# A gated delta-rule layer with a binary-weight MLP: norm sums by a moving operand in four column groups, the inverse block turned by VectorE, gates projected a chunk ahead

**Profiler page.** The page is one execution under the profiler, slowest core; times in us unless marked ns, Lnnn a source line. Parts: engine busy times, 40 slices in busy tenths (PEclk is TensorE's granted clock), DMA queues, the critical chain, the costliest instruction groups (busy, mean ns, idle before and its releaser), DMA issues.

```text
span 1990.0 us, 58780 instructions
## 1 busy us (share of the span) xinstructions
PE 1510.7 (76%) x24864; PEld 1165.4 (59%) x24864; DVE 902.7 (45%) x1749; ACT 760.4 (38%) x1130; POOL 1000.6 (50%) x1236
## 2 busy tenths in 40 slices
PE   3355588888878788787878788786878878886885
PEld 2242466757566466656656575665657565765675
DVE  6454444444444544453454445344454444444312
ACT  1333343434435344343524344442433444352332
POOL 3004765564564555465464547447355645646521
PEclk9756678777878887787888787787887778688978
DMA  7902303113130402203040210314031131303120
GB/s 160 92 3 45 75 24 73 31 24 69 31 79 25 86 25 43 55 20 80 24 85 25 71 28 20 78 27 83 24 76 31 21 70 31 78 25 61 25 40 6
DMA packets 230482, 97.93 MB, mean 49 GB/s; under 512 B 201792, under 2 KB 216384, under 8 KB 229952
## 3 DMA queue, kind: packets, MB, share of 16 engines
q1 hardware_dynamic: 230208, 93.99, 23.2%
HBM read 68.26 MB, written 25.70 MB: 47 GB/s over the span
## 4 chain that ended last, share of the span: by engine, by line
PE 59%; DVE 14%; issue 11%; DMA 6%; ACT 5%; SPq 4%; POOL 1%; DVEq 0%; ACTq 0%; POOLq 0%
PE pair L571 11%; PE conv_bank L563 5%; PE pair L637 5%; PE pair L598 5%; DVE cv L1144 4%; PE pair L579 4%; PE pair L704 3%; PE pair L687 3%; PE pair L624 3%; PE pair L742 3%; PE pair L723 3%; PE pair L660 3%; DMA turned_scratch<-turned 3%; DVE decay L1170 2%; PE pair L587 2%
## 5 line engine op out<-in xcount | busy, mean ns | idle before, releaser
L1144 DVE SCALAR_TENSOR_TENSOR cv<-conv_bank,conv_sb,cv 128x256 f32<-128x256 f32 x768 | 316.4, 476 | 187.7 <-ACT cv L888 187.6
L563 PE MATMUL conv_bank<-xc,w_qk_sb 128*128 128x268 f32 x512 | 175.3, 472 | 153.5 <-DVE cv L1144 148.8
L475 POOL TENSOR_TENSOR inverse<-inverse,outer 128x31 f32<-128x31 f32 (+15 forms) x496 | 271.9, 548 | 38.9
L473 POOL TENSOR_TENSOR outer<-blocks,inverse 128x31 f32<-128x31 f32 (+15 forms) x496 | 264.5, 533 | 52.9 <-DMA blocks<-blocks_scratch 16.8
L479 POOL TENSOR_TENSOR state<-state,cum 128x1024 f32<-128x1024 f32 x32 | 61.9, 1934 | 358.4 <-PE pair L660 358.4
L571 PE MATMUL pair<-w_v_sb,xc 128*64 128x512 f32 x1024 | 228.0, 598 | 0.0
L563 PEld LDWEIGHTS conv_bank<-xc,w_qk_sb 128*128 128x128 f32 x512 | 100.1, 216 | 206.1 <-DVE cv L1144 174.3
L449 POOL TENSOR_TENSOR qk<-qk,cum 128x1024 f32<-128x1024 f32 x64 | 168.9, 2658 | 17.1 <-issue 9.4
L439 POOL TENSOR_TENSOR diagw<-scan_start,w_tok 128x1024 f32<-128x1024 f32 x32 | 60.8, 1901 | 218.3 <-DVE decay L1170 102.0
L888 ACT ACTIVATE cv<-conv_bank,conv_sb 128x256 f32<-128x256 f32 x256 | 113.0, 474 | 130.7 <-PE conv_bank L563 112.4
L598 PE MATMUL pair<-ones,sq 64*64 64x1 f32 x4096 | 103.5, 221 | 66.1 <-issue 55.3
(11 more groups left out here) (138 smaller groups left out, 2726.7 us busy)
## 6 DMA issues: line engine op xcount, KB each, us to landing
decay<-decay_scratch SPq DMA_DIRECT2D x64, 256.0 KB, 4.9
cum<-cum_scratch SPq DMA_DIRECT2D x64, 256.0 KB, 3.9
blocks<-blocks_scratch SPq DMA_DIRECT2D x16, 512.0 KB, 6.6
inverse_scratch<-inverse SPq DMA_DIRECT2D x16, 512.0 KB, 6.0
V<-inverse_scratch SPq DMA_DIRECT2D x64, 128.0 KB, 3.8
blocks_scratch<-Lt_lo SPq DMA_DIRECT2D x32, 128.0 KB, 2.8
blocks_scratch<-Lt_hi SPq DMA_DIRECT2D x32, 128.0 KB, 3.3
turned_scratch<-turned SPq DMA_DIRECT2D x16, 256.0 KB, 6.9
```

Of the source, the lines that this page charges most:

```text
L473: link(tt(part, blocks[:, 0:r, r:r + 1].broadcast_to([LANES, r, w]), inverse[:, r:r + 1, r:BLK].broadcast_to([LANES, r, w]), ALU.mult), 2 * n)
L475: link(tt(inverse[:, 0:r, r:BLK], inverse[:, 0:r, r:BLK], part, ALU.subtract), 2 * n + 1)
L563: mm(bank_a[n % 2][:, 0:B * CW], w_qk_sb[:, 128 * n:128 * n + 128], xc[:, at.par, :, :].rearrange("p b t -> p (b t)"), start=True, stop=Tr ...
L1144: ins = stt(c4, bank_a[k][:, 0:B * CW].rearrange("p (b t) -> p b t", t=CW)[:, :, tap:tap + C], conv_sb[:, n, tap:tap + 1], c4, ALU.mult, A ...
```

**Starting point.**

| | before |
|---|---|
| time, median of 3 | 1984.13 us (1983.98 to 1985.87) |
| profiled execution, its own time | 1991.78 us |
| its span, first to last instruction | 1990.0 us |
| mean granted TensorE clock | 0.804 of 2.4 GHz |
| PE / weight load / DVE / ACT / POOL busy | 76% / 59% / 45% / 38% / 50% |
| chain that ended last, by engine | PE 59%, DVE 14%, issue 11%, DMA 6%, ACT 5%, SP queue 4% |
| one chunk in the steady state | 112.8 us (values of chunk c+1, pair 0, begin at 964.90 and at 1077.70) |

**Task.**

```
xn = layernorm(x);  q,k,v,z = split(xn @ W_in)            # 16 heads of 64
q,k,v = silu(depthwise_causal_conv4(q,k,v))
beta = sigmoid(xn @ W_b);  g = -exp(max(A_log,-2.3)) * softplus(xn @ W_a + dt_bias)
q = l2norm(q) / 8;  k = l2norm(k)
for t:                                                    # per sequence and head
    S = S * exp(g_t);  S += outer(k_t, (v_t - k_t S) * beta_t);  o_t = q_t S
y = norm_w * rmsnorm(o) * silu(z);   x = x + y @ W_o
h = layernorm(x); x = x + s2*(2relu(s1*(2relu(s0*[h,-h]@(+-1 k0)))@(+-1 k1)))@(+-1 k2)
```

**Patch.**

- The squares of a group of four q or k tiles go, for both pairs at once, into the convolution's buffer `cv`. They are the moving operand (512 columns); the weights are a selector of 128x32 with two columns of ones. Four matmuls write the four column groups of 32 of one PSUM bank, four groups of tiles accumulate into it. ScalarE copies the result (`nT`), and two transposes bring it to the layout by tokens. VectorE and ScalarE then treat both pairs in one step.
- `T11` is no longer made by ScalarE and fetched from DRAM: VectorE transposes the 32x32 blocks of V that are in place. SyncE's order changes: the inverse is stored and fetched first, and the Gram blocks of chunk c+1 are put between.
- silu(z) has a buffer for each pair. It is projected in the chunk before, beside that chunk's second `values`, and not at the start and the middle of its own.
- GpSimd multiplies by the gate earlier in its list and runs rounds 20 to 29 of the substitution in one piece; VectorE's scans, the Gram blocks and the MLP of the chunk's end are in another order.

The diff, cut:

```diff
 def pre_fills():
-    return [("N0", 0), ("N1", 0), ("KT0", 0), ("KT1", 0), ("G00", 0), ("G01", 0), ("G10", 0), ("G11", 0), ("V0", 0), ("V1", 0),
-            ("N0", 1), ("N1", 1), ("KT0", 1), ("KT1", 1), ("G00", 1), ("G01", 1), ("G10", 1), ("G11", 1)]
-
-
-
-CHUNK_FILLS = (("Zp0", 0), ("yT1", -1), ("Wo1", -1), ("M0", 0), ("KS0", 0), ("T0", 0), ("M1", 0), ("KS1", 0), ("T1", 0),
+    return [("NS", 0), ("NT", 0), ("KT0", 0), ("KT1", 0), ("G00", 0), ("G01", 0), ("G10", 0), ("G11", 0), ("V0", 0), ("V1", 0),
+            ("Zp0", 0), ("Zp1", 0), ("NS", 1), ("NT", 1), ("KT0", 1), ("KT1", 1), ("G00", 1), ("G01", 1), ("G10", 1), ("G11", 1)]
+
+
+
+CHUNK_FILLS = (("yT1", -1), ("Wo1", -1), ("M0", 0), ("KS0", 0), ("T0", 0), ("M1", 0), ("KS1", 0), ("T1", 0),
                ("x2T1", -1), ("Z0", 0), ("h01", -1), ("Z1", 0), ("h11", -1), ("O0", 0), ("S0", 0), ("ff1", -1),
-               ("O1", 0), ("S1", 0), ("V0", 1), ("N0", 2), ("Zp1", 0), ("yT0", 0), ("N1", 2),
-               ("KT0", 2), ("Wo0", 0), ("KT1", 2), ("V1", 1), ("G00", 2), ("G01", 2), ("x2T0", 0), ("G10", 2), ("h00", 0), ("G11", 2),
-               ("h10", 0), ("ff0", 0))
+               ("O1", 0), ("S1", 0), ("V0", 1), ("yT0", 0), ("NS", 2), ("NT", 2),
+               ("KT0", 2), ("Wo0", 0), ("KT1", 2), ("Zp0", 1), ("V1", 1), ("Zp1", 1), ("G00", 2), ("x2T0", 0), ("G01", 2), ("h00", 0),
+               ("G10", 2), ("h10", 0), ("G11", 2), ("ff0", 0))
...
         outer = sb("outer", 256)
-        turned = sb("turned", BLK, BLK)
         v = sb("v", NQ, H, HD)
-        zg = sb("zg", H, HD)
+        zg = sb("zg", NQ, H, HD)
...
-            def put_turned(at):
-                sp.wait_ge(turned_done, at.c + 1)
-                sp.dma_start(turned_dram.rearrange("b n s t -> (b n) s t"), turned[0:HD, :, :]).then_inc(inverse_out, 16)
-
             def get_inverse(at):
                 if not (isinstance(at.c, int) and at.c == 0):
                     sp.wait_ge(*is_full("Z1", step_on(at, -1)))
                     sp.sem_inc(settle_sp, 1)
-                sp.wait_ge(inverse_out, at.c * 32 + 32)
+                sp.wait_ge(inverse_out, at.c * 16 + 16)
                 for b in range(2):
-                    sp.dma_start(T11[QUAD(b, 0), :, :, :].rearrange("p q h t -> p (q h) t"), turned_dram[b].rearrange("n s t -> s n t")).then_inc(vt_in, 16)
                     for k in range(2):
                         sp.dma_start(V[QUAD(b, k), :, :, BLK * k:BLK * k + BLK].rearrange("p q h t -> p (q h) t"),
...
-                if nxt2:
-                    for q in range(NQ):
-                        sp.wait_ge(*is_empty(f"G{q}1", n1))
-                        load_decay(n2, q)
                 put_inverse(at)
                 if nxt:
+                    put_blocks(n1)
+                get_inverse(at)
+                if nxt:
                     get_blocks(n1)
-                put_turned(at)
-                get_inverse(at)
+                if nxt2:
+                    for q in range(NQ):
+                        load_decay(n2, q)
                 if prev:
...
                         load_x(step_on(at, 3))
-                    sp.wait_ge(*is_full("Zp1", at))
-                    load_xz(n1)
                 sp.wait_ge(*is_empty("Wo0", at))
                 load_residual(at, 1)
                 if nxt2:
-                    put_blocks(n2)
+                    sp.wait_ge(*is_full("Zp1", n1))
+                    load_xz(n2)
...
-            nc.gpsimd.memset(ones[:], 1.0).then_inc(consts_done, 1)
+            link(nc.gpsimd.memset(sel[:], 0.0))
+            for g in range(4):
+                for a in range(2):
+                    link(nc.gpsimd.memset(sel[BH(a), g, 2 * g + a:2 * g + a + 1], 1.0))
+            nc.gpsimd.sem_inc(consts_done, 1)
...
                 if nxt:
                     substitute(n1, 0, 20)
                 decay_state(at, 0)
+                gate(at, 0)
                 decay_state(at, 1)
-                gate(at, 0)
-                if nxt:
-                    substitute(n1, 20, 26)
                 gate(at, 1)
                 if nxt:
-                    substitute(n1, 26, 30)
+                    substitute(n1, 20, 30)
                 if nxt2:
...
-            def norms(at, q):
-                ps = halves(fill(f"N{q}", at))
+            def norm_sums(at):
+
+                ps = fill("NS", at)
                 for g in range(4):
-                    pe.wait_ge(sq_done, at.c * 8 + 4 * q + g + 1)
+                    pe.wait_ge(sq_done, at.c * 4 + g + 1)
                     settled()
-                    for k in range(4):
-                        for a in range(2):
-                            for b in range(2):
-                                last = mm(ps[BH(b), a, fours(g).start + k:fours(g).start + k + 1], sq[BH(a), g % 2, k, C * b:C * b + C], ones[BH(a), :],
-                                          start=True, stop=True)
-                    if g < 3:
+                    for j in range(4):
+                        last = mm(ps[32 * j:32 * j + 32, 0:B * C], sel[:, fours(g).start // 4, :], cv[:, 4 * (g % 2) + j, :],
+                                  start=(g == 0), stop=(g == 3), skip_group_check=True)
+                    if g < 2:
                         last.then_inc(sq_free, 1)
-                filled(f"N{q}", at, last)
+                filled("NS", at, last)
+
+            def norms_to_tokens(at):
+                pe.wait_ge(*is_empty("NS", at))
+                ps = fill("NT", at)
+                for q in range(NQ):
+                    last = turn(ps[:, 512 * q:512 * q + 128], nT[:, 128 * q:128 * q + 128], ident[:])
+                filled("NT", at, last)
...
-                gates(at, 0)
...
                 if nxt:
                     values(n1, 0)
-                if nxt2:
-                    norms(n2, 0)
-                gates(at, 1)
                 gated_T(at, 0)
                 if nxt2:
-                    norms(n2, 1)
+                    norm_sums(n2)
+                    norms_to_tokens(n2)
+                if nxt2:
                     keys_to_tokens(n2, 0)
                 out_project(at, 0)
                 if nxt2:
                     keys_to_tokens(n2, 1)
                 if nxt:
+                    gates(n1, 0)
                     values(n1, 1)
+                    gates(n1, 1)
                 if nxt2:
                     gram(n2, 0, 0)
+                normed_T(at, 0)
+                if nxt2:
                     gram(n2, 0, 1)
-                normed_T(at, 0)
+                layer0(at, 0)
                 if nxt2:
                     gram(n2, 1, 0)
-                layer0(at, 0)
+                layer1(at, 0)
                 if nxt2:
                     gram(n2, 1, 1)
-                layer1(at, 0)
                 layer2(at, 0)
...
-            def squares(at, q, lo=0, hi=4):
-                for g in range(lo, hi):
-                    act.wait_ge(silu_done, at.c * 4 + g + 1)
-                    if g < 2:
-                        if not (isinstance(at.c, int) and at.c * NQ + q == 0):
-                            pq, pat = (0, at) if q == 1 else (1, step_on(at, -1))
-                            act.wait_ge(*is_full(f"N{pq}", pat))
-                    else:
-                        act.wait_ge(sq_free, at.c * 6 + 3 * q + g - 1)
-                    go(sq[:, g % 2, :, :].rearrange("p n (b t) -> p n b t", t=C), qk[:, at.par, fours(g), 2 * q:2 * q + 2, :], ACT.Square).then_inc(sq_done, 1)
+            def squares(at):
+                act.wait_ge(silu_done, at.c * 4 + 4)
+                for g in range(4):
+                    if g >= 2:
+                        act.wait_ge(sq_free, at.c * 2 + g - 1)
+                    go(cv[:, 4 * (g % 2):4 * (g % 2) + 4, :], qk[:, at.par, fours(g), :, :].rearrange("p n b t -> p n (b t)"), ACT.Square).then_inc(sq_done, 1)
+
+            def norm_rows(at):
+                if not (isinstance(at.c, int) and at.c == 0):
+                    act.wait_ge(*is_full("NT", step_on(at, -1)))
+                evacuate("NS", at, nT[:], pair("NS", at)[:, 0:B * C])
...
-                act.wait_ge(gated, at.c * NQ + q)
-                evacuate(f"Zp{q}", at, flat(zg[:]), pair(f"Zp{q}", at)[:, :], ACT.Silu)
+                if not (isinstance(at.c, int) and at.c == 0):
+                    act.wait_ge(gated, at.c * NQ + q - 1)
+                evacuate(f"Zp{q}", at, flat(zg[:, q, :, :]), pair(f"Zp{q}", at)[:, :], ACT.Silu)
...
-            def turn_blocks(at):
-                act.wait_ge(subst, at.c * SUBST + SUBST)
-                act.wait_ge(inverse_out, at.c * 32)
-                go(turned[0:HD, :, :], inverse[0:HD, :, :].rearrange("p s t -> p t s"), ACT.Copy).then_inc(turned_done, 1)
-
...
                 if nxt2:
-                    squares(n2, 0)
+                    squares(n2)
                 if nxt:
                     values(n1, 0)
-                gates(at, 1)
-                if nxt2:
-                    squares(n2, 1)
                 gated_T(at, 0)
```

(168 more changed lines are left out.)

**Predicted.** TensorE was taken to set the pace, in chunks of 112.8 us; 3.5 + 3.7 + 1.5 + 2 = 10.7 us, less 3 for waits, gave 7.7 us a chunk, 116 us over 15 chunks: 1868 us, range 1825 to 1930.

**Outcome.** Run time went up by 1.3%.

The changed kernel took 2011.36 us (median of 4 runs, 2006.69 to 2020.41) against 1985.0 us: ratio 1.0133, 95% interval 1.01 to 1.0166. It is 1.3% slower. The profiled execution took 2020.41 us (span 2018.7 us). In the changed kernel the sums are L592 with the transposes at L602, the gates L574, the values L566, the first corner matmuls L688, S L672, the turn L1193, the second norm's last step L1254.

A forecast was written before the change was run, and what follows sets the result against it.

The forecast's parts named there:

- sums: Sums of squares, each chunk: 10.6 us before, about 7 us with four 32-wide matmuls running together; 3.5 us saved.
- gates: Gate matmuls, each chunk: 3.71 us for two at half clock, 1.9 us a pair beside the values; 3.7 us saved.
- the turned block out of the chain: Chunk start: 6.94 us store leaves, 3.98 us load stays, VectorE transpose of one to two us added; 1.5 us saved.
- the end of the chunk: Chunk end, 9.80 us with TensorE working 5.84: earlier VectorE scans give 2 us back, partly offset by Gram block order.
- less 3 for waits: Whole chunk: other engines' waits give back perhaps 3 us of the 10.7 us gained at best, leaving 7.7.
- the prediction's way to the slower side: Column groups run one after another (14 us, not 10.6), fetch waits behind last Gram blocks' put: about 1995 us; slower 0.08.
- convolution 1.5: Chunk start: going by convolution once the turned block's store leaves the chain, 1 to 2 us gained beyond the gates.
- tail 2: Chunk end: the 2 us that earlier VectorE scans should give back.

**Why the prediction was wrong.**

The prediction was 1868 us (1825 to 1930), 116 us faster, from four gains a chunk: sums 3.5 us, gates 3.7, the turned block out of the chain 1.5, the end of the chunk 2, less 3 for waits. Measured was 1.3% slower (ratio 1.0133, 1.01 to 1.0166).

The main cause is two places in engines' lists, and not the operations themselves: VectorE's transpose of the inverse block ("the turn") stands behind a step that waits for a late store, and GpSimd's multiplication by the gate stands one place too early. With both put right, and all the rest of the change kept, the kernel ran at 0.9601 (0.9562 to 0.9641) of the time before, 79 us faster. So the rest of the change gains 4%, and these two places cost 5.3% of the time before. On the 1985.0 us of the kernel before that ratio is 1906 us, an estimate: inside the range that was forecast for the change as made, and 38 us above its 1868.

**The turn was priced by its duration alone, 1 to 2 us, and not by its place; this was the step that failed most.** The prediction said that the 6.94 us store of the turned block leaves the chain, a VectorE step of one to two us is added, and the start of the chunk then goes by convolution, 1 to 2 us shorter. The transpose took 1.24 us, as estimated. But it stood behind the second norm of the chunk before, and that writes into `o_out`, whose store SyncE issued behind 1.5 MB of loads. VectorE waited 5.73 us for that store, and with it the corner matmuls (the first of a chunk's solve), which before had depended on no second norm. The corner waited for the turn 84.3 us in 16 chunks. With the turn moved one place ahead it waited 18.7 us and the kernel took 3.4%, 67 us, less. With the store issued ahead of the loads instead, it took 2.9% less. So it was not V's own fetch, as the prediction's way to the slower side had it (the fetch behind the put of the last Gram blocks): with the turn ahead it waited for V in two of 16 chunks, 12.7 us in all. The kernel before showed the sign: its second norm had already waited 36.1 us in 11 cases for that store. The corner did not depend on it, and in the chunk that was read the norm's result, ready at 1036.60, was used by TensorE from 1047.99 on only.

How the store came to be late: in this trace, issued behind the loads at 1036.04 it was waited for until 1042.6; issued ahead of them, it was waited for in one chunk of the run only (4.6 us instead of 69.2 us in all). The Trainium skill, DMA: Bandwidth & Descriptors, section Queues, rings and completion order, says that each DMA engine takes a ring's descriptors in order; the two runs agree with that.

**The early gate was not priced at all.** The prediction counted GpSimd's order for the scans only. The gate of pair 0, moved ahead of a state decay, runs at the time of VectorE's `o_var` of pair 0 (16 elements in each partition), which took 2.10 us instead of 0.17 and ended with the gate. The taps of the next two convolution tiles and the state sum come 1.9 us later, TensorE waits 4.07 us instead of 2.25 for the output slot of S, which that sum empties, and the solve, from the first corner matmul to the values of the next chunk, took 46.7 us instead of 42.0. With the gate back behind the decay it took 43.1 us, and the kernel 1.6%, 32 us, less. The same line moved in the kernel before made that stretch 3.5 us longer (45.5) but the next one 3.1 us shorter, and the kernel 0.6% slower (0.3 to 0.9%). In the changed kernel the next stretch gained nothing by it (26.3 with it, 25.9 without). One difference stands in the traces: in the kernel before, pair 1's `o_var` had been the long one of the two (1.89 to 2.03 us), and the early gate made it short (mostly 0.17) as it made pair 0's long; in the changed kernel both are long with the early gate. Whether that made the next stretch shorter is not shown. Shown is that the same 2 us, added at pair 0's step, cost the changed kernel 1.6%. The Trainium skill, SBUF — State Buffer, section Who interferes with whom, says that a VectorE instruction with two inputs in SBUF contends with a GpSimd instruction that reads SBUF; `o_var` has two such inputs, and the trace agrees (2.10 against 0.17 us).

**The gates: right in kind, too large in size.** Forecast: 3.7 us a chunk less, 1.9 instead of 3.71 us for each pair's two matmuls. They now run at full clock beside the values, 1.9 us a pair, 606 ns an instruction instead of 874, as forecast. But the 3.71 us had been read from one pair; over the run the old gates were busy 93.9 us, 2.9 us a pair, so that the new ones save 32 us (2.0 us a chunk). With the 15.3 us of idle time that stood before the old ones it is 3.0 us a chunk.

**The sums of squares: total nearly right, in part by luck, and the gain lost to a wait.** Forecast: 7 us for sums, copy and transposes, 3.5 us saved. Four 32-column groups do run together: four matmuls took 0.64 us at full clock, and the whole, from the first sum to the end of the two transposes, 7.5 us in the chunk read (986.26 to 993.75). The luck: the forecast, like the description of the change, took 512 moving columns, 0.88 us for four; the kernel has 256. Part of the sums runs below full clock (0.59 over the first two groups of tiles, 1.74 us), so that they are busy 3.2 us a chunk where 3.5 was forecast, and the transposes with their wait for the copy take 3.2 us where 2.5 was forecast. Sums with their waits went from 169.6 to 124.1 us, 2.8 us a chunk. But the old sums of pair 0 had also stood between the values and the transposes of the gated output. In the new order those transposes come first and wait 42.6 us in all instead of 5.2, as much as 37 of the 45 us gained. This is read from the two traces; no run put the sums back between. In the 124.1 us, the transposes of the sums wait 40.5 us for ScalarE, which in the chunk read first loads a table (1.28 us), makes v and copies yT. From the values of pair 0 to those of pair 1, where this and half of the gates' gain should have given 5.3 us, the time fell by 1.5 us only (27.8 to 26.3).

**The end and the start of the chunk: about right once the turn is in place, parts not measured apart.** From V1, the values of pair 1, to the next chunk's first corner matmul, the forecast was about 5.4 us of gain (half of the gates' 3.7, convolution 1.5, tail 2). The change as made gave 0.8 us (44.2 to 43.4); with the turn moved ahead it was 5.5 us (38.7). How these divide between the three was not tried.

**The allowance for other engines' waits, 3 us a chunk, was too small.** Even with both orders right, a chunk gained 6.2 us (114.1 to 107.9), not 7.7; as made it lost 2.3 us.

**What to carry to other kernels.**

When an operation on the critical path is moved to another engine, price its place as well as its duration: list what stands ahead of it in that engine's order, and what each of these waits for; a wait on which the critical path did not depend before (36.1 us here) becomes the path's own. When an engine's list is reordered, look at what the engine it contends with (here VectorE for GpSimd) does at that time, and how soon the result that it holds up is needed. A stretch that the change doesn't touch and that is longer after it (42.0 to 46.7 us here) is the quickest pointer to such a cost.

**What the runs showed of the hardware.**

- Four fp32 matmuls with 128 rows, 32 weight columns and 256 moving columns, each into its own 32 output partitions, took 0.64 us together at a granted clock of 1.00 (eight instructions in the trace), about a third of the 1.9 us that one behind the other would take at the pace of the gates (1.9 us for two of 512 columns, so 0.47 us for 256).
- A VectorE step over 128x16 elements with two inputs took 0.17 us alone and 1.8 to 2.2 us beside a GpSimd multiplication of 2.4 us, in four kernels. The VectorE sum with one input ahead of it (128x1024), which overlaps GpSimd's decay of the state, took 1.21 to 1.22 us in all cases.
- A transpose of the 32x32 blocks of a 128x1024 fp32 tile took 1.24 us on VectorE.
- Behind TensorE's idle time of 4.07 us the next matmuls ran at half clock (0.50, that is 1.2 GHz): 64 instructions of S took 1.99 us, where in the kernel before, behind 2.25 us, they took 1.16 us at 1.00. The length of the idle time alone does not decide it: with the gate put back they stood behind 2.16 us and still ran at 0.50 in 1.99 us. In the 5.6 us without a matmul ahead of the corner the granted clock was 0.50:

```profile
1038.70:1044.30 5.60, 0.00 (x0) 0.02 (x1) 1.63 (x3) 0.47 (x1) 4.74 (x12) 0.50 0.47 105
```
